# Cross-attention and expert layer: TensorE's work of a slot in five phases, four score tiles at once

## What was changed

TensorE's work of a slot now runs in this order: `scores_t(i)`; `out_t(i-2)`, `project(i-3)`, `keys`, `values`, `normed2_t`, `heads_t(i-2)`; `scores(i+2)` for all four tiles; `weighted(i-1)` whole; `queries`, `small`, `shift_t(i+1)`. The score tiles use `psT[0]`, `psT[1]`, `psS[0]`, `psS[1]`. The quotients and the output transposes come one slot later, the second norm, the logits and the ranks one to three, and the scatters three. ScalarE and VectorE follow in a new order. `early` and `late` of TensorE become `keys`, `queries`, `values` and `normed2_t`, which hold the same matmuls; the ranks' part of `psA` moves to its second half. The core of the diff:

```diff
-FIRST, LAST = -5, 4 * (QUADS - 1) + 9
+FIRST, LAST = -5, 4 * (QUADS - 1) + 12
...
+            def bank_of(t):
+                return (psT[0], psT[1], psS[0], psS[1])[t]
             def scores_t(n):
                 p = n // 2
                 W(pe, "shT_sb", n + 1)
                 W(pe, "qm_ready", p + 1)
+                W(pe, "exp_done", 4 * n)
                 for t in range(NG):
                     r = slice(32 * t, 32 * t + 32)
-                    W(pe, "exp_done", 4 * (n - 1) + t + 1)
+                    if t < 2:
+                        W(pe, "max_done", 4 * min(n + 1, NB - 1) + t + 1)
                     mm(psT[t][:, :], Kf[r, p % 3, heads(n)], Qm[r, p % 2, :, heads(n)], start=True, stop=False,
...
-            def scores(n, t):
-                if t == 0:
-                    W(pe, "km_ready", p + 1)
-                    W(pe, "q_ready", p + 1)
-                    W(pe, "on_ready", n - 3)
-                elif t == 1:
-                    W(pe, "x2_ready", n - 4)
-                else:
-                    W(pe, "max_done", 4 * n + t - 1)
-                mm(psS[t % 2][:, :], Qr[r, p % 2, heads(n)].bitcast(F32R), Km[r, p % 2, :, heads(n)].bitcast(F32R),
+            def scores(n):
+                p = n // 2
+                W(pe, "km_ready", p + 1)
+                W(pe, "q_ready", p + 1)
+                for t in range(NG):
+                    if t < 2:
+                        W(pe, "exp_done", 4 * (n - 2) + t + 1)
+                        if n < 2:
+                            W(pe, "max_done", 4 * (n - 1) + t + 1)
+                    elif t == 2:
+                        W(pe, "max_done", 4 * (n - 1) + 3)
+                        W(pe, "on_ready", n - 3)
+                    else:
+                        W(pe, "max_done", 4 * (n - 1) + 4)
+                        W(pe, "x2_ready", n - 4)
+                    r = slice(32 * t, 32 * t + 32)
+                    mm(bank_of(t)[:, :], Qr[r, p % 2, heads(n)].bitcast(F32R), Km[r, p % 2, :, heads(n)].bitcast(F32R),
+                       start=True, stop=True, tile_position=(32 * t, 0)).then_inc(S["s_ps"], 1)
...
             def shift_t(n):
                 W(pe, "max_done", 4 * (n + 1))
-                if n < 3:
-                    W(pe, "shT_sb", n)
-                W(pe, "ot_sb", n - 2)
+                W(pe, "ot_sb", n - 1)
+                if n < 2:
+                    W(pe, "shT_sb", n)
...
+                if seq(i):
+                    scores_t(i)
+                if seq(i - 2):
+                    out_t(i - 2)
+                if seq(i - 3):
+                    project(i - 3)
+                p, v, q = pair_if(i, -4), pair_if(i, -1), pair_if(i, 7)
+                if p is not None:
+                    keys(p, i)
+                if v is not None:
+                    values(v, i)
+                if q is not None:
+                    normed2_t(q, i)
+                if seq(i - 2):
+                    heads_t(i - 2)
+                if seq(i + 2):
+                    scores(i + 2)
+                if seq(i - 1):
+                    weighted(i - 1)
+                if p is not None:
+                    queries(p)
+                if i % 2:
+                    small(i)
                 if seq(i + 1):
                     shift_t(i + 1)
-                small(i)
-                if seq(i):
-                    scores_t(i)
...
@@ ScalarE's slot @@
-                if seq(i + 1):
-                    shift_out(i + 1)
                 if seq(i):
                     exponentials(i, 0)
+                    exponentials(i, 1)
                 if seq(i - 2):
                     heads_out(i - 2)
-                if seq(i):
-                    exponentials(i, 1)
                 early(i)
                 if seq(i):
                     exponentials(i, 2)
+                    exponentials(i, 3)
                 if seq(i - 1):
                     sums_out(i - 1)
-                if seq(i):
-                    exponentials(i, 3)
                 late(i)
+                if seq(i + 1):
+                    shift_out(i + 1)
...
@@ VectorE's slot, the parts on the sequence before the maxima @@
-                rc, rp = quad_if(i, 8), quad_if(i, 9)
-                q = pair_if(i, 6)
+                rc, rp = quad_if(i, 10), quad_if(i, 12)
+                q = pair_if(i, 8)
...
+                if seq(i - 2):
+                    quotients(i - 2)
...
+                if seq(i - 3):
+                    residual(i - 3)
+                for t in range(2):
+                    if seq(i + 2):
+                        maxima(i + 2, t)
...
-                if seq(i - 1):
-                    quotients(i - 1)
-                if seq(i - 2):
-                    residual(i - 2)
...
@@ GpSimd @@
-                q, p, km, qm = pair_if(i, 4), pair_if(i, -5), pair_if(i, -3), pair_if(i, -2)
+                q, p, km, qm = pair_if(i, 5), pair_if(i, -5), pair_if(i, -3), pair_if(i, -2)
...
-                if seq(i - 10):
-                    scatter(i - 10)
+                if seq(i - 13):
+                    scatter(i - 13)
```

More of the change, by code:

```diff
@@ L288, in heads @@
                 return slice((n % 2) * P, (n % 2 + 1) * P)
-            def shift_t(n):
-                W(pe, "max_done", 4 * (n + 1))
-                if n < 3:
-                    W(pe, "shT_sb", n)
-                W(pe, "ot_sb", n - 2)
-                for j in range(NJ):
-                    ins = nc.tensor.transpose(psX1[:, j * P:(j + 1) * P], NM[:, n % 2, j * P:(j + 1) * P], ident)
-                ins.then_inc(S["shT_ps"], 1)
+            def bank_of(t):
+                return (psT[0], psT[1], psS[0], psS[1])[t]
             def scores_t(n):
@@ L313, in scores_t @@
                        tile_position=(32 * t, 0)).then_inc(S["st_ps"], 1)
-            def scores(n, t):
-                p = n // 2
-                if t == 0:
-                    W(pe, "km_ready", p + 1)
-                    W(pe, "q_ready", p + 1)
-                    W(pe, "on_ready", n - 3)
-                elif t == 1:
-                    W(pe, "x2_ready", n - 4)
-                else:
-                    W(pe, "max_done", 4 * n + t - 1)
-                r = slice(32 * t, 32 * t + 32)
-                mm(psS[t % 2][:, :], Qr[r, p % 2, heads(n)].bitcast(F32R), Km[r, p % 2, :, heads(n)].bitcast(F32R),
[L328 to L346, removed]
             def out_t(n):
@@ L356, in out_t @@
                 ins.then_inc(S["d_ps"], 1)
[L358 to L363, removed]
             def project(n):
@@ L371, in project @@
                 mm(psS[1][:, 0:D], OT[:], WoT[:], start=True, stop=True).then_inc(S["f_ps"], 1)
[L373 to L380, removed]
-                    else:
-                        W(pe, "q_ready", min((i + 3) // 2 + 1, PAIRS))
-                else:
-                    q = pair_if(i, 6)
[L385 to L388, removed]
+            def scores(n):
[10 more added lines that the diff above has]
+                        W(pe, "on_ready", n - 3)
+                    else:
+                        W(pe, "max_done", 4 * (n - 1) + 4)
[3 more added lines that the diff above has]
+                       start=True, stop=True, tile_position=(32 * t, 0)).then_inc(S["s_ps"], 1)
@@ new lines, in weighted @@
+            def weighted(n):
+                W(pe, "exp_done", 4 * (n + 1))
+                W(pe, "oT_sb", n)
+                if n == 0:
+                    W(pe, "shT_sb", n + 2)
+                W(pe, "v_sb", n // 2 + 1)
+                for b in range(2):
+                    for odd in range(2):
+                        for c in range(4):
+                            h = 2 * (4 * b + c) + odd
+                            w = VW * h - 16 * odd
+                            ins = mm(psX1[32 * c:32 * c + 32, b * P:(b + 1) * P],
+                                     Vst[:, (n // 2) % 2, n % 2, w:w + 32], Ex[:, n % 2, h * P:(h + 1) * P],
+                                     start=(odd == 0), stop=(odd == 1), tile_position=(0, 32 * c))
+                ins.then_inc(S["pv_ps"], 1)
@@ new lines, in heads_t, with shift_t @@
+            def heads_t(n):
+                W(pe, "on_ready", n + 1)
+                W(pe, "shT_sb", min(n + 3, NB))
+                if not seq(n + 2):
+                    W(pe, "ot_sb", n + 1)
+                nc.tensor.transpose(psX1[:, 0:P], On[:], ident).then_inc(S["e_ps"], 1)
+            def shift_t(n):
+                W(pe, "max_done", 4 * (n + 1))
+                W(pe, "ot_sb", n - 1)
+                if n < 2:
+                    W(pe, "shT_sb", n)
+                for j in range(NJ):
+                    ins = nc.tensor.transpose(psX1[:, j * P:(j + 1) * P], NM[:, n % 2, j * P:(j + 1) * P], ident)
+                ins.then_inc(S["shT_ps"], 1)
@@ new lines, in keys @@
+            def keys(p, i):
+                q, r = pair_if(i - 1, 7), quad_if(i - 1, 11)
+                if q is not None:
+                    W(pe, "lg_in", q + 1)
+                if r is not None:
```

(130 more changed lines are left out.)

## The computation

```python
# attention: x (32,128,128), ctx (32,128,128)
q = layernorm(x)
Q, K, V = heads(q @ Wq.T + bq), heads(ctx @ Wk.T + bk), heads(ctx @ Wv.T + bv)
attn = softmax(einsum("bhqd,bhkd->bhqk", Q, K) * 8 ** -0.5)
x = x + merge(einsum("bhqk,bhkd->bhqd", attn, V)) @ Wo.T + bo
# routed experts
h = layernorm(x)
e = argmax(h @ Wr + br)                      # one expert per token
h = gelu(h @ W1[e] + b1[e]); h = gelu(h @ W2[e] + b2[e])
x = x + h @ W3[e] + b3[e]
```

## The kernel as it stood

| what | value |
|---|---|
| median time, three runs | 400.09 us |
| profiled execution, its time / its span | 400.08 / 398.3 us |
| busy in the span: TensorE, ScalarE, VectorE | 87%, 56%, 51% |
| 60 to 180 us (three stretches of 40): TensorE busy | 39.81, 39.80, 39.73 us |
| the same: ScalarE busy | 26.97, 26.58, 27.05 us |
| the same: VectorE busy | 26.66, 27.18, 27.03 us |
| 220 to 250 us: TensorE busy, granted clock | 13.87 of 30 us, 0.79 |
| one exponential, one row maximum (mean of 100 to 180 us) | 603 ns, 683 ns |
| ScalarE's copies OT, OTs, xnT, Kf, x2T, Vst, Qr, Qf | 361, 373, 372, 479, 383, 372, 474, 467 ns |
| start of the shift transposes of three slots | 101.96, 108.86, 115.16 us |
| one score matmul alone (32x512) | 0.49 us |
| one scatter in the chain of waits at the end of the attention, start to start | 1.27 us |

### Its profile

One profiled execution on the slowest core, in us unless ns is written; L12 is line 12 of the kernel. 1 busy time (PEld: TensorE's weight loads), 2 busy tenths in 40 slices (PEclk: granted clock), 3 DMA queues, 4 the chain that ended last, 5 costly groups with the idle time before them and its releaser, 6 DMA issues.

```text
span 398.3 us, 10440 instructions
## 1 busy us (share of the span) xinstructions
PE 348.0 (87%) x3251; PEld 258.7 (65%) x3251; DVE 201.2 (51%) x631; ACT 223.8 (56%) x597; POOL 210.6 (53%) x356
## 2 busy tenths in 40 slices
PE   0699999999999999999999751299999999999990
PEld 0354556565656565656565441189999999999990
DVE  2345757575767676766657355314444444444410
ACT  1237766667666766676666611046666666666650
POOL 4765453565759756866665357104444444444440
PEclk9999999999999999999999995569999999999996
DMA  5999100000000000000000005311122221111100
GB/s 150 302 402 405 38 0 2 2 2 16 14 30 13 30 15 28 25 19 14 28 28 28 30 27 171 90 33 48 57 55 63 63 66 62 59 59 55 53 14 0
DMA packets 19156, 25.83 MB, mean 65 GB/s; under 512 B 3234, under 2 KB 14372, under 8 KB 19120
## 3 DMA queue, kind: packets, MB, share of 16 engines
q1 hardware_dynamic: 15760, 18.52, 14.3%
q0 software_dynamic: 2784, 6.32, 4.7%
q10 hardware_dynamic: 576, 0.53, 0.6%
HBM read 17.85 MB, written 7.95 MB: 65 GB/s over the span
## 4 chain that ended last, share of the span: by engine, by line
PE 84%; POOL 3%; DVE 3%; issue 2%; DMA 2%; SPq 2%; ACT 2%; POOLq 0%; ACTq 0%
PE bank L501 18%; PE bank L327 10%; PE bank L487 9%; PE bank L308 9%; PE bank L342 9%; PE bank L510 4%; PE bank L297 4%; PE bank L371 3%; PE bank L436 3%; PE bank L431 2%; PE bank L363 2%; PE bank L312 2%; PE bank L355 2%; PE bank L417 2%; DVE NM L662 2%
## 5 line engine op out<-in xcount | busy, mean ns | idle before, releaser
L662 DVE TENSOR_REDUCE NM<-bank 128x4 f32<-128x512 f32 x128 | 87.0, 683 | 65.5 <-PE bank L327 63.2
L540 ACT ACTIVATE Ex<-bank 128x512 f32<-128x512 f32 x128 | 76.4, 603 | 29.3 <-PE bank L312 29.3
L984 POOL DMA_INDIRECT out<-OUT,G x39 | 38.7, 992 | 76.0 <-DVE OUT L861 74.2
L501 PE MATMUL bank<-H,W2s 128*128 128x128 f32 x624 | 77.4, 278 | 0.0
L501 PEld LDWEIGHTS bank<-H,W2s 128*128 128x128 f32 x624 | 74.2, 195 | 0.0
L845 DVE COPY Ws<-WAll 128x774 f32 x39 | 22.0, 565 | 81.9 <-PE bank L510 80.4
L625 ACT ACTIVATE H<-bank,Ws 128x128 f32<-128x128 f32 x78 | 28.6, 367 | 45.4 <-PE bank L501 45.4
L327 PE MATMUL bank<-Km,Qr 32*128 32x512 f32 x128 | 48.5, 513 | 2.0 <-ACT Qf L572 1.0
L616 ACT ACTIVATE H<-bank,Ws 128x128 f32<-128x128 f32 x156 | 44.7, 368 | 6.4 <-PE bank L487 3.9
L931 POOL TENSOR_TENSOR rstd<-mv,C 128x2 f32<-128x2 f32 x16 | 11.5, 716 | 65.2 <-DVE mv L697 65.2
L487 PE MATMUL bank<-GT,Ws 128*128 128x128 f32 x312 | 43.2, 284 | 1.1 <-ACT GT L607 1.1
(11 more groups left out here) (100 smaller groups left out, 518.2 us busy)
## 6 DMA issues: line engine op xcount, KB each, us to landing
G<-scratch SPq DMA_DIRECT2D x39, 128.5 KB, 2.0
W2All<-in_w SPq DMA_DIRECT2D x8, 512.0 KB, 10.9
WAll<-in_wa SPq DMA_DIRECT2D x8, 387.0 KB, 10.4
Rows<-in_x SPq DMA_DIRECT2D x7, 256.0 KB, 5.9
ctxs<-in_ctxT SPq DMA_DIRECT2D x7, 256.0 KB, 6.2
scratch<-PadTile SPq DMA_DIRECT2D x5, 128.5 KB, 4.3
out<-OUT,G POOLq DMA_INDIRECT x39, 2.4
scratch<-PadTile ACTq DMA_DIRECT2D x4, 128.5 KB, 4.2
```

The source lines that it names most:

```text
L501: ins = mm(ps2[h][:, 0:P], W2s[:, u, f * D2 + h * P:f * D2 + (h + 1) * P], H1[:, u, f, :], start=(f == 0), stop=(f == 3))
L540: A(Ex[:, n % 2, t * 512:(t + 1) * 512], psT[t][:, :], ACT.Exp, scale=SCALE).then_inc(S["exp_done"], 1)
L662: V.tensor_reduce(NM[:, n % 2, 32 * t:32 * t + 129 * (NJ - 1) + 1:129], psS[t % 2][:, :].rearrange("p (a b) -> p a b", b=P), axis=AX.X, op ...
L984: G_.indirect_dma_start(out=out, out_offset=bass.IndirectOffsetOnAxis(ap=G[:, c % NG6, 2 * D:ROW].bitcast(I32), axis=0), in_=OUT[:, c % NU ...
```

## On the chip

The kernel now needs 0.51% more time.

The change makes the kernel slower by half a per cent: 402.5 us against 400.49 us (medians of 20 runs each), ratio 1.0051 with a 95% interval of 1.0032 to 1.0071. The profiled execution took 401.48 us, its span is 399.7 us. That is 1.40 us more than the profiled execution of the kernel before (400.08 us), so the two traces can account for 1.4 of the 2.0 us between the medians.

What follows compares the result with a forecast made beforehand. The prediction took a loop through both TensorE and ScalarE to bound each slot: its terms were given as 7.1 us, 0.45 us over the slot now, 14 us in 32 slots, hence 414 us, range 394 to 430 us.

Steps and rivals of the forecast that it cites:

- What TensorE saves: In each slot, four score matmuls at once save about 0.8 us and fewer mode changes perhaps 0.4 us; slot about 5.4 us if TensorE-limited.
- fewer changes of tile mode: On TensorE in each slot, four fewer changes of tile mode save perhaps 0.4 us more.
- That ScalarE becomes part of the loop: Shift transposes moved to the slot's end make the next transposed scores wait for ScalarE's copy, which before had a slot's slack.
- How long the loop is: The loop through TensorE and ScalarE takes 7.1 us a slot, 0.45 us over the slot now.
- heads, pair's copies, two exponentials, sums: Loop term after the wait for the transposed heads, through ScalarE's copy of the sums: 2.2 us.
- copy of the shift, with the hand-over to it: Loop term: ScalarE's copy of the shift transposes, 0.59 us.
- transposed scores to the first exponential: Loop term at the slot's opening, from the first transposed score to the first exponential: 1.39 us.
- the hand-over from ScalarE to TensorE: Loop term counted twice, ahead of the shift transposes and after their copy: 0.35 us each.
- wait for the transposed heads: Loop term: from the first exponential, two exponentials, then waiting for heads that come behind the projections; 1.6 us, an estimate.
- The slot before: Time between runs of shift transposes before the change: 6.30 and 6.90 us, 6.6 us in the mean, times 32 slots.
- The end: About two more scatters left behind the last normalized rows, some 2 us; the start may give back a little.
- The faster side: Estimated waits overlap more than counted: slot 6.2 us, time 390 us; faster by over 1% had chance 0.21.

## Afterwards

### Why the prediction was right in its mechanism and wrong in its size

The prediction was 414 us, slower by 14 us; measured were 402.5 us, slower by 2 us. The main cause of the outcome is this: the change took 0.96 us of TensorE's work out of each of the twenty middle slots, and in the same move made the opening matmuls of a slot wait for ScalarE's copy of the transposes that close the slot before. The loop through ScalarE that this closes takes 6.4 us, almost as long as TensorE's work of a slot before (6.5 us), and so nearly all of the saving was given back. The mean slot is 6.42 us before and after. With only the wait for that copy taken away (the scores take the maxima of the sequence before), the kernel took 378.0 us, 24.5 us less.

**What TensorE saves: nearly right.** The prediction counted 0.8 us for four score matmuls at once and 0.4 us for fewer changes of tile mode, 1.2 us together, and a slot of about 5.4 us if TensorE stayed the limit. In the middle slots TensorE's work fell by 0.96 us, from 6.52 to 5.56 us. The rows of one slot before the change, against those after it, show where most of it comes from:

```profile
111.86 0.64 PE L342 MATMUL bank<-Ex,Vst 128*32 128x128 f32 x16
112.43 0.50 PE L327 MATMUL bank<-Km,Qr 32*128 32x512 f32 x1
112.86 0.65 PE L342 MATMUL bank<-Ex,Vst 128*32 128x128 f32 x16
113.44 0.49 PE L327 MATMUL bank<-Km,Qr 32*128 32x512 f32 x1
```

From start to the start of the next instruction, the scores took 0.43, 0.43 and 0.42 us in three pieces, and 0.58 us at once after the change (111.13 to 111.71 us there): 0.70 us less. The weighted sums took 0.57 and 0.58 us in two pieces, and 1.01 us in one (111.71 to 112.72 us): 0.14 us less. The 0.4 us for the changes of mode stood on no row, and no run shows it. The Trainium skill ("TensorEngine Tiling (Array Packing)", Key Properties) says that a change of tiling mode drains the engine; the trace agrees in sign, but no run here separates the drains from the rest.

**That ScalarE becomes part of the loop: right.** The prediction said that the shift transposes, moved to the end of a slot, put their copy on the path. The trace shows TensorE waiting 0.68 us for that copy and 0.21 us for the copy of the sums ahead of the transposes. Transposes worth 0.44 us, added to TensorE in that wait, cost nothing (401.4 us), and the same ones in the kernel before cost 14.2 us (414.5 us). The same page of the Trainium skill (PSUM Bottleneck) warns that tiling speeds up TensorE and not the copies out of PSUM; the trace agrees: the copy takes 0.59 us before and after, hidden before and on the path now.

**How long the loop is: wrong, 7.1 us against 6.4 us.** Term by term, from the timelines after the change, for the loop that starts with the exponential at 109.85 us (the measured slots alternate between 6.38 and 6.47 us, and their middle mean is 6.43 us):

| step of the loop | predicted | measured |
|---|---|---|
| first exponential to the transposed heads being taken over | 1.6 us | 1.39 us |
| heads, pair's copies, two exponentials, sums | 2.2 us | 2.16 us |
| ScalarE to TensorE (sums to shift transposes) | 0.35 us | 0.14 us |
| shift transposes | 0.6 us | 0.64 us |
| copy of the shift, with the hand-over to it | 0.59 us | 0.61 us |
| ScalarE to TensorE (copy to transposed scores) | 0.35 us | 0.05 us |
| transposed scores to the first exponential | 1.39 us | 1.39 us |
| sum | 7.1 us | 6.38 us |

The step that failed is the hand-over from ScalarE to TensorE, put at 0.35 us twice: it took 0.14 and 0.05 us, which is 0.51 us of the 0.70 us. The estimated wait for the transposed heads was 0.21 us too long. The 0.35 us were read from the chain of waits of the kernel before, as the gap between an exponential that ended at 222.61 us and weighted sums that began at 222.96 us. That gap is no hand-over. The timeline of ScalarE, before the change, shows what stood in it:

```profile
222.01 0.60 ACT L540 ACTIVATE Ex<-bank 128x512 f32<-128x512 f32 x1 [1.04 <-PE bank L312]
222.50 0.36 ACT L545 ACTIVATE OT<-bank,Bqkv 128x128 f32<-128x128 f32 x1
222.75 1.08 ACT L540 ACTIVATE Ex<-bank 128x512 f32<-128x512 f32 x2
```

In the program these weighted sums wait for the exponentials of the sequence before, which were done at 219.08 us, and for the heads' copy `OT`, which uses their bank; the exponential at 222.01 us is not theirs. `OT` ended at 222.86 us, so the hand-over was 0.10 us, and the chain had booked the rest as "issue". With 0.10 us in both places the prediction's own sum would have been 6.6 us, the slot that it set it against, and the forecast no change.

**The slot before: right for the middle slots, not for all 32.** The prediction took the mean of two neighbouring slots, 6.90 and 6.30 us, for every slot. In the twenty middle slots the mean is 6.56 us, but in the first eight it is 6.10 us: the second norm and the logits of the first sequences reach TensorE only from 59 us on, so it has less to do (5.88 us of work a slot, against 6.52 us). The new loop does not get shorter with TensorE's work: after the change the first eight slots take 6.45 us and the middle ones 6.43 us. So the middle slots gained 2.7 us together, and the first eight lost 2.9 us. That the mean slot came out the same is a balance of the two that no step of the prediction contains: chance. (A slip of less weight: the prediction's terms add up to 7.08 us, 0.48 us over 6.60 us, which is 15 us in 32 slots and not 14.)

**The end: the right size, its cause not shown.** The prediction put some 2 us on two more scatters behind the last normalized rows, and left them out of its 414 us. The traces show ten scatters where there were eight, from the same start (238.44 and 238.45 us) to a last start 2.78 us later, of which 1.45 us is left when the first expert tile reaches TensorE (256.28 and 257.73 us), because the last data land sooner after their issue (4.02 and 5.51 us). The rest of the two traces cancels: the weights of the transposed scores run from 24.7 to 223.7 us after and from 26.2 to 225.3 us before, the same length 1.5 us earlier, and the longer tail of later stages loses that lead. That the scatters make the loss is argued from these two profiled executions, and they show 1.45 us of the 2.0 us. A run that issued three scatters earlier gave 400.4 us, which fits, but its interval overlaps that of the change, it moved the last norm back as well, and its first expert tile came only 0.48 us earlier; it stays open.

**The faster side.** The prediction's strongest way to a gain was a slot of 6.2 us and 390 us, if the waits overlapped more than counted. The loop was shorter than counted, but only down to 6.4 us.

### What to carry to other kernels

When work is taken from the engine that is busy all the time, list what each of its instructions waits for in the new order, and add up the loop that goes out to another engine and back: the slot is the longer of the two, and here the loop happened to be about as long as the work had been (6.43 and 6.52 us). Moving a producer next to its consumer removes the slack that hid the copy between them; a copy of 0.59 us cost nothing with a slot of slack and about 0.7 us a slot without it. Measure a repeating stage over all of its repeats, see whether the first ones hold less work than the rest, and before a gap in a chain of waits is used as the price of a hand-over, look at the other engine's timeline in that gap.

### What the runs showed of the hardware

- A hand-over from ScalarE to a waiting TensorE took 0.05 us (copy to transposed scores) and 0.14 us (sums to shift transposes), and one from TensorE to ScalarE 0.02 us by the modelled ends.
- Four 32-row score matmuls (32x512) in different row groups took 0.56 us, two took 0.50 us and one 0.49 us; to the start of the next instruction it was 0.58, 0.43 and 0.42 us.
- The granted clock of TensorE stayed at 1.00 (2.4 GHz) from 60 to 220 us, with waits of 0.21 and 0.68 us in every slot and the engine busy 33.5 to 34.6 of 40 us, as it had been with the engine busy 39.0 to 39.8 of 40 us.
